# Eight-core two-layer transformer: where the weight casts are issued in the first attention

### What does this kernel compute?

```python
x = x + L0_attn(layernorm(x))   # 16 heads of 64, rope on q and k, softmax over 2048 keys, Wo
x = x + L0_ffn(layernorm(x))    # 8 experts, top 2 of them per token:
    # h = gelu(einsum('nc,ech->neh', xf, w_fc) + b_fc)     w_fc: 8 x 1024 x 4096 float32
    # y = sum over experts of combine * (h @ w_proj + b_proj)
x = x + L1_attn(layernorm(x))   # 16 query heads, 4 key and value heads, causal
x = x + L1_ffn(layernorm(x))    # 64 slots, gated update, slots spread back to the tokens
```

### What was edited?

In GpSimd's loop the cast moves ahead of the rotation, and it is counted by the group G and no longer by the attention step Q. Cast G is issued just before rotation G, for G from 0 to 63. Before, cast Q came behind rotation Q + 10, and casts 54 to 63 had no rotation left beside them. `NE` is 8 and `NG` is 64.

```diff
                 wcopy(0)
                 for Q in range(-LEAD, NQ):
                     G = Q + LEAD
+                    if G < 8 * NE:
+                        w_cast(K, gp, st, G)
                     if G < NG:
                         if G % 8 == 4 and G // 8 + 1 < NP:
                             wcopy(G // 8 + 1)
                         rotate(G)
-                    if Q >= 0:
-                        w_cast(K, gp, st, Q)
                 gp.wait_ge(S["sc"], 8 * 8 * (NP - 1))
```

### What does the profiler show before the change?

How to read it: one execution, slowest core, us unless ns; L and a number is a source line. 1 busy time by engine, 2 the same in 40 slices (tenths; PEclk the granted TensorE clock), 3 DMA queues, 4 the chain that set the end, 5 groups by cost and what they waited for, 6 DMA issues and landing times. The chain is left out here.

```text
span 3758.0 us, 51567 instructions; the slowest of 8 cores (3522.7 to 3758.0 us)
## 1 busy us (share of the span) xinstructions
PE 3082.3 (82%) x17649; PEld 1599.9 (43%) x17649; DVE 1202.6 (32%) x1845; ACT 1397.3 (37%) x1962; POOL 1201.8 (32%) x1529
## 2 busy tenths in 40 slices
PE   6999999977209888889999988888886668887775
PEld 3433333313105555555566655555554332223443
DVE  5466666641530000000000000000002437885433
ACT  1388888870101111111111111111113448995331
POOL 3343343400030101004566655555551103331000
PEclk8788888877557777777888889898997789998876
DMA  5199999997829999999877396996106536722433
GB/s 147 26 110 114 111 110 111 99 122 193 238 99 246 231 225 227 223 225 209 183 178 200 92 225 135 218 258 151 24 18 168 191 90 85 108 34 97 139 110 141
DMA packets 281185, 555.34 MB, mean 148 GB/s; under 512 B 57096, under 2 KB 143712, under 8 KB 263976
## 3 DMA queue, kind: packets, MB, share of 16 engines
q0 software_dynamic: 215792, 367.30, 56.4%
q1 hardware_dynamic: 65144, 184.74, 15.1%
HBM read 884.31 MB, written 160.43 MB: 278 GB/s over the span
## 5 line engine op out<-in xcount | busy, mean ns | idle before, releaser
L1154 ACT ACTIVATE m_mix<-m_pa,m_b1s 128x256 bf16<-128x256 f32 x736 | 307.5, 471 | 1404.6 <-PE m_pa L1114 981.2
L522 ACT ACTIVATE AXA<-a_psc,a_sma 128x1024 bf16<-128x1024 f32 x512 | 551.6, 1124 | 116.1 <-PE a_psc L431 115.6
L1127 PE MATMUL m_py<-m_ring,m_mix 128*128 128x512 bf16 x1472 | 403.8, 431 | 81.1 <-DVE m_mix L1200 41.4
L1127 PE MATMUL m_py<-AXA,m_mix 128*128 128x512 bf16 x1472 | 391.0, 423 | 43.9 <-DMA AXA<-L_ffn_w_proj 24.9
L1114 PE MATMUL m_pa<-m_xst,AXA 128*128 128x256 bf16 x2944 | 395.3, 298 | 32.0 <-issue 26.9
L1114 PE MATMUL m_pa<-m_xst,m_ring 128*128 128x256 bf16 x2944 | 389.5, 298 | 9.0 <-issue 5.7
L1114 PEld LDWEIGHTS m_pa<-m_xst,AXA 128*128 128x128 bf16 x2944 | 311.2, 106 | 124.6 <-issue 62.1
L444 PE MATMUL a_pcx<-AXA,a_vx 128*128 128x512 bf16 x1024 | 358.6, 437 | 0.3 <-ACT AXA L522 0.3
L1200 DVE TENSOR_TENSOR m_mix<-m_py,m_mix 128x512 f32<-128x512 f32 x92 | 57.1, 684 | 933.9 <-PE m_py L1127 476.3
L1114 PEld LDWEIGHTS m_pa<-m_xst,m_ring 128*128 128x128 bf16 x2944 | 312.6, 106 | 95.1 <-issue 32.9
L1083 POOL DMA_INDIRECT m_ring<-L_ffn_w_proj,m_iu x240 | 239.7, 999 | 227.0 <-PE m_py L1127 139.4
(11 more groups left out here) (382 smaller groups left out, 3159.4 us busy)
## 6 DMA issues: line engine op xcount, KB each, us to landing
w1s<-L_ffn_w_fc POOLq DMA_DIRECT2D x64, 1024.0 KB, 18.6
m_ring<-L_ffn_w_proj POOLq DMA_DIRECT2D x32, 1024.0 KB
m_ring<-w1s SPq DMA_DIRECT2D x32, 1024.0 KB, 10.4
AXA<-w1s SPq DMA_DIRECT2D x32, 1024.0 KB, 10.8
AXA<-L_ffn_w_proj POOLq DMA_DIRECT2D x32, 1024.0 KB
ys<-m_mix POOLq DMA_DIRECT2D x46, 512.0 KB
b_wt<-wsb SPq DMA_DIRECT2D x48, 256.0 KB, 2.8
xs<-m_zr SPq DMA_DIRECT2D x46, 256.0 KB, 10.9
```

Of the source, the lines that this page charges most:

```text
L522: s.activation(pt(U), ps_sc[:, U % 2, :], AF.Exp, bias=negm(p)[:, hh:hh + 1], scale=0.125).then_inc(S["ex"], 1)
L1127: ins = te.matmul(ps_y[:, u, n * 512:(n + 1) * 512], hb(c)[:, j * 256 + u * 128:j * 256 + (u + 1) * 128], w2r(c)[:, j * 1024 + n * 512:j * ...
L1154: ins = s.activation(hb(c)[:, j * 256:(j + 1) * 256], ps_a[:, g, jj * 256:(jj + 1) * 256], AF.Gelu_apprx_tanh, bias=SB1S[:, 32 * (sl % 2) ...
```

### What were the times without the change?

| | us |
|---|---|
| median of 3 executions | 3736.38 |
| lowest and highest | 3727.35 and 3778.99 |
| profiled execution, its own time | 3759.6 |
| span of its slowest core, core 1 | 3758.0 |
| TensorE busy in this span | 3082.3 (82%) |
| ScalarE busy | 1397.3 (37%) |
| VectorE busy | 1202.6 (32%) |
| GpSimd busy | 1201.8 (32%) |
| casts of `w_fc` | 64 of 1024 KB written |

### What did the forecast say?

The prediction took the end of the first attention to be bound by transfers. Taking 35.4 + 10.3 = 45.7 us of waits off the path and charging nothing measurable in normalisation gave about 3691 us, between 3660 and 3727.

### What happened to the run time?

New time over old: 0.957, so faster.

| | before | changed |
|---|---|---|
| median, us (executions) | 3757.68 (4) | 3604.69 (4) |
| lowest and highest, us | 3727.35 and 3802.40 | 3568.76 and 3749.94 |
| span of the slowest core in the profile, us | 3758.0 | 3575.7 |

The changed kernel is faster: the ratio is 0.957, with a 95% interval of 0.951 to 0.964. Some executions of either kernel run with a lower TensorE clock on half of the chip, and the ratios leave these out with others over 1.5% above the fastest, so they differ from the quotients of the medians and rest on two executions of the changed kernel here and in the later comparison. That one had more rounds and gave 0.976 (0.964 to 0.988); it stands among the experiments.

A forecast was written before the change was run, and what follows sets the result against it.

The forecast's parts named there:

- What bounds the end of attention: End of first attention: transfers bind; a burst of ten casts, the last at 789.5 us, holds up output weights' copies and loads.
- The saved wait: Before the output projection: TensorE's waits of 35.4 us for the last weight copy and 10.3 us for VectorE go, 45.7 us.
- The cost in normalisation: In normalisation: ten early casts at up to 18.6 us each fit DMA shares of 0.32 and 0.00; nothing measurable charged.
- The feared rival: In normalisation: x and projection weights queue behind casts, ten steps each wait 18.6 us, giving 3876 us; slower by over 2%: 0.04.

### Why was the prediction right in its mechanism and wrong in its size?

The main cause of the gain is a removed stall: transfers of the casts, not GpSimd's work, held up the end of the first attention, and ten of the casts now use DMA time that lay idle while x was normalised. On core 5, which has TensorE's full clock, the gap between the last exponential of attention and the output projection fell from 111.7 to 6.7 us. In later executions the change made cores 0 to 3 faster by 90.0 us (3560.8 to 3470.8), and with only five of the ten casts early by 56.4 us.

- **What bounds the end of attention: right.** The forecast named the last ten casts and the loads and copies of the output weights Wo that share the DMA engines with them. With the Wo copies put ahead of the last ten casts the projection started at once, but the next stage waited 107.6 us for its router weights, which GpSimd loads behind those casts, and the kernel came to 0.994 (0.990 to 0.999) of the time before. With the same 64 casts spread beside attention and no burst at all, attention grew to 675.7 us and the ratio was 1.002 (0.995 to 1.009). Neither of these two orders gave as much as 1%; the earlier start did. That no other order at the end could help is not shown: loading the router weights, too, ahead of the ten casts was not tried.
- **The saved wait: mis-sized, and the step that failed.** The forecast took 35.4 + 10.3 = 45.7 us off the path, TensorE's waits for the last copy of Wo and for VectorE, read from core 1, the slowest of the profile. Core 1 had TensorE at 0.81 of the full clock in attention, took 10.4 us for one of the 64 steps ((820.6 - 154.1) / 64), and so gave the casts almost all the time that they needed. Core 5 of the same execution, at full clock, took 9.4 us ((740.0 - 140.7) / 64), while its casts went out at 10.0 us each ((786.3 - 158.2) / 63). They fell behind, and TensorE waited 109.8 us for the Wo copies and 11.1 us for VectorE, 120.9 us together. The sooner TensorE is done with attention, the longer it waits for the same transfers: on all eight cores the projection starts between 831.4 and 858.0 us, though the last exponential starts anywhere from 735.0 to 820.6 us. The slowest core was among those that hid most of the stall.
- **The cost in normalisation: not nothing.** The forecast charged none, and took 18.6 us, the median landing on core 1, as the most that a cast takes. On core 5 the first exponential came 13.6 us later. From 60 to 90 us the DMA share went from 0.32 to 1.03, and TensorE's busy time in these 30 us from 29.09 to 19.28 us. The tiles of x landed after a median of 13.9 us where it was 5.2 (last figure of the second line). First the kernel before, then the changed one, core 5:

```profile
60.00:90.00 30.00, 29.09 (x200) 17.04 (x201) 21.31 (x50) 6.89 (x18) 9.74 (x13) 1.00 0.32 96
...
a_qkb<-x SPq DMA_DIRECT2D x16, 512.0 KB, 5.2
```

```profile
60.00:90.00 30.00, 19.28 (x131) 10.99 (x129) 12.48 (x30) 4.80 (x12) 6.85 (x10) 0.92 1.03 165
...
a_qkb<-x SPq DMA_DIRECT2D x16, 512.0 KB, 13.9
```

- **A longer attention: not foreseen.** On core 5 attention took 17.0 us longer, on core 4 34.5 and on core 3 0.5. In the changed kernel GpSimd was held in issuing casts for 27.5, 43.7 and 0 us on these cores, in the same order of size; that the one causes the other is not shown by an experiment.
- **The feared rival, slower because x queues behind the casts, did not win.** Its mechanism is there, in the later landing of x, but it cost 13.6 us and not the 186 us of ten whole landings.
- **The sum.** On core 5: 105.0 us of gap and 12.2 us of projection saved, 13.6 and 17.0 us paid, the next stage 86.6 us earlier by these, 88.0 us by its own start. The forecast had 45.7 us saved where it was 117.2, and nothing paid where it was 30.6; the two errors go opposite ways, and the first is the larger. Its 3691 us stood for 1.2%, about half of what the change gives, and its upper chance, faster by over 2%, had only 0.10.
- **What stays open.** The first comparison gave 4.3%, which is 160 us of the median of 3757.68 us. The stall explains about 90 us. A later and longer comparison of the same two kernels gave 2.4% (1.2 to 3.6%), which the stall explains whole. In the profile of before, cores 0 to 3 had a mean clock of 0.811 to 0.815 over the whole kernel; after, all eight had 0.890 to 0.907. From the one profile to the other cores 0 to 3 became 131 to 222 us faster, but cores 4 to 7, whose clock was 0.886 to 0.893 before, only 56 to 94 us. On core 1 the experts alone, which the change does not touch, took 1712 us before and 1637 us after. The low clock does not belong to the kernel before: in 28 of its 29 later executions the mean clock of cores 0 to 3 was 0.87 to 0.89. The clock of the timed executions of the kernel before in that first comparison is not recorded, so the remaining 70 us are not put down to the change.

### What carries over to other kernels?

A stream of background transfers has a rate of its own: compare its time per step with the time per step of the engine that it runs beside, and on a core at full clock, before a wait at its end is priced. Where the stream was the longer (10.0 us a cast beside steps of 9.4 us), the two rearrangements tried here, Wo ahead of its end and an even spread, only moved the wait; an earlier start, in a stretch whose DMA share was low (0.32 and 0.00), removed it. Read a stall on more than the slowest core: here the cores with the slow TensorE were the ones on which the transfers kept up.

### What did the runs show of the hardware?

- Issuing a DMA from GpSimd was not always a matter of 0.82 us. With casts outstanding that took up to 128.9 us to land on core 5, GpSimd stood still for 35.74 and 75.85 us between one cast and the next, where its program has no wait, and everything behind it in its program with it.
- With attention at full clock on core 5 (300 to 600 us) the DMA engines were at a share of 1.04 to 1.06 while they moved only 109 to 114 GB/s; the same core moved 216 GB/s at a share of 0.67 from 850 to 900 us. By these rows a stretch that is mostly casts from DRAM to DRAM with a change of type took about three times the engine time per byte counted, an estimate from 1.05 / 109 against 0.67 / 216.
- In one execution of one program the kernel before had TensorE at 0.81 of full clock on cores 0 and 1 and at 0.98 to 1.00 on the other six (300 to 400 us). With the clock the stall differed, too: TensorE waited 42.7 and 45.7 us on cores 0 and 1 and 106.3 to 120.9 us on the others.
